# Unread bfloat16 products at TensorE's waits in a fused decoder layer

## The edit

A helper issues n products whose result is never read: 125 rows of the bfloat16 identity (128 columns) against 125 x 512 of `pick`, into bank 2. It is called ahead of the waits of the levels (2 products each, for the batch before, so not in the first batch's levels) and of six places of the cross attention (2, 2 in each of four rounds, 4, 2 in each of four rounds, 2).

```diff
             w = Waits(e)
 
+            def keep_warm(b, n):
+
+                if b >= 0:
+                    w.wait_ge(*out_v.at(b, "r1"))
+                    w.wait_ge(*con_a.at(0, "pick"))
+                    for _ in range(n):
+                        e.matmul(banks[2], ident_bf[0:KH, :], pick[0:KH].rearrange("p n k -> p (n k)")[:, 0:512], start=True, stop=True)
+
...
                     else:
+                        keep_warm(b - 1, 2)
                         w.wait_ge(*(lev_v if n < 7 else lev_a).at(b, f"c{n - 1}"))
...
                 yield T + 3.0
+                keep_warm(b, 2)
                 w.wait_ge(*x_a.at(b, "x1T"))
...
                     w.wait_ge(*con_v.at(0, "drop"))
+                    keep_warm(b, 2)
                     for u in range(2):
...
                 yield T + 21.0
+                keep_warm(b, 4)
                 w.wait_ge(*x_v.at(b, "lo"))
...
                     yield T + 22.5 + 4.0 * m
+                    keep_warm(b, 2)
                     w.wait_ge(*x_a.at(b, "mT"))
...
                 yield T + 38.5
+                keep_warm(b, 2)
                 w.wait_ge(*x_a.at(b, "e7"))
```

## The program it belongs to

```python
x = layernorm(x + gla(x))                       # 4 heads, scan over positions
#   S = exp(g)[..., None] * S + k[..., None] * v[..., None, :];  o = q @ S
x = layernorm(x + cross_attention(x, ctx, mask))  # softmax(Q K^T / 4) V, then W_o
x = layernorm(x + moe(x))                       # shared + sum over top 2 of 8 experts
```

## Baseline

| what | before |
|---|---|
| median of the times | 1067.97 us |
| the profiled execution: its own time | 1064.75 us |
| its span, first to last instruction | 1062.9 us |
| TensorE busy (products) | 755.8 us, 71% |
| VectorE / ScalarE / GpSimd busy | 545.4 / 395.9 / 279.5 us |
| mean granted TensorE clock | 0.711 |
| chain that ended last | PE 50%, DVE 25%, ACT 14%, issue 4%, POOL 4% |

### One profiled run, no edit

How to read it: one execution, slowest core, us unless ns; L and a number is a source line. 1 busy time by engine, 2 the same in 40 slices (tenths; PEclk the granted TensorE clock), 3 DMA queues, 4 the chain that set the end, 5 groups by cost and what they waited for, 6 DMA issues and landing times.

```text
span 1062.9 us, 19520 instructions
## 1 busy us (share of the span) xinstructions
PE 755.8 (71%) x7664; PEld 493.7 (46%) x7690; DVE 545.4 (51%) x1441; ACT 395.9 (37%) x844; POOL 279.5 (26%) x260
## 2 busy tenths in 40 slices
PE   0375586687777777777777886565789899999900
PEld 0153354444544444444444554333578566666600
DVE  4765636645554654663662633613665333333357
ACT  0547154154254244334334222454224344443300
POOL 3131310310310220130130020195056122222264
PEclk9986656656556556656656656655899999999955
DMA  5530000000000000000000000860012111112134
GB/s 200 161 132 1 1 2 1 2 1 1 1 2 1 1 2 1 1 2 1 1 2 1 2 2 1 308 225 5 1 65 101 40 61 61 56 56 61 46 114 133
DMA packets 39876, 49.27 MB, mean 46 GB/s; under 512 B 5649, under 2 KB 31983, under 8 KB 39788
## 3 DMA queue, kind: packets, MB, share of 16 engines
q1 hardware_dynamic: 34796, 37.51, 10.7%
q0 software_dynamic: 3072, 8.39, 2.5%
q10 hardware_dynamic: 1920, 2.13, 0.6%
HBM read 31.51 MB, written 16.52 MB: 45 GB/s over the span
## 4 chain that ended last, share of the span: by engine, by line
PE 50%; DVE 25%; ACT 14%; issue 4%; POOL 4%; DMA 2%; ACTq 0%; POOLq 0%; SPq 0%; DVEq 0%
PE psum L886 9%; PE psum L908 5%; PE psum L762 3%; ACT early L984 3%; PE psum L728 2%; PE psum L773 2%; PE psum L778 2%; PE psum L832 2%; PE psum L692 2%; PE psum L846 2%; PE psum L662 2%; POOL early L499 2%; POOL early L525 2%; DVE late L1491 2%; DVE early L1401 2%
## 5 line engine op out<-in xcount | busy, mean ns | idle before, releaser
L886 PE MATMUL psum<-early,late 128*128 x449 | 103.3, 379 | 2.8 <-issue 1.9
L468 POOL TENSOR_TENSOR early<-early 128x256 f32<-128x256 f32 x56 | 48.0, 857 | 185.9 <-PE psum L662 137.3
L515 POOL TENSOR_TENSOR late<-late 128x512 bf16<-128x512 f32 x39 | 42.5, 1090 | 145.5 <-ACT late L1199 145.5
L762 PE MATMUL psum<-late 32*77 32x256 f32 x256 | 71.1, 646 | 8.3 <-ACT late L1119 7.3
L886 PEld LDWEIGHTS psum<-early,late 128*128 128x128 bf16 x468 | 45.8, 98 | 48.5 <-issue 2.5
L1677 DVE TENSOR_TENSOR late<-late,psum 128x512 f32<-128x512 f32 x39 | 26.9, 690 | 70.3 <-PE psum L886 67.3
L493 POOL TENSOR_TENSOR x<-x,late 128x512 f32<-128x512 f32 x8 | 9.3, 1159 | 192.0 <-ACT late L1105 192.0
L908 PE MATMUL psum<-early,late 128*128 x468 | 57.3, 273 | 0.0
L1437 DVE SCALAR_TENSOR_TENSOR early<-psum,st,early 128x512 f32<-128x512 f32 x16 | 12.0, 750 | 87.6 <-PE psum L692 78.1
L454 POOL TENSOR_TENSOR early<-x,early 128x512 f32<-128x512 f32 x40 | 52.3, 1331 | 6.8 <-DMA x<-in_x 6.8
L477 POOL TENSOR_TENSOR early<-early 128x512 f32<-128x512 f32 x16 | 17.5, 1091 | 137.3 <-DVE early L1437 137.3
(11 more groups left out here) (279 smaller groups left out, 1747.0 us busy)
## 6 DMA issues: line engine op xcount, KB each, us to landing
x_slots<-zeros SPq DMA_DIRECT2D x1, 4992.0 KB, 21.7
late<-x_slots SPq DMA_DIRECT2D x39, 128.0 KB, 2.2
y_slots<-late SPq DMA_DIRECT2D x39, 128.0 KB, 1.7
early<-in_w1T SPq DMA_DIRECT2D x8, 512.0 KB, 10.5
early<-in_w3T SPq DMA_DIRECT2D x8, 512.0 KB, 10.3
early<-in_w2T SPq DMA_DIRECT2D x8, 512.0 KB, 10.5
x<-in_x SPq DMA_DIRECT2D x8, 256.0 KB, 9.2
out<-late SPq DMA_DIRECT2D x16, 128.0 KB, 2.6
```

The costliest lines, as they stand in the source:

```text
L468: e.tensor_tensor(Kv[:, :, :, 0], Kv[:, :, :, 0], F_[:, :, :, 1:2].to_broadcast([P, DC, nb, h]), ALU.mult).then_inc(*lev_g.of(b, f"k{n}"))
L515: e.tensor_tensor(tl_r[k % 2], h_r[k % 2], th_r[k % 2], ALU.subtract).then_inc(*th_g.of(k, "lo"))
L762: e.matmul(banks[6 + k][0:S2, u * L:(u + 1) * L], xkz[32 * g:32 * g + 32, c, b, u, :], xq[32 * g:32 * g + 32, c, :], start=u == 0, stop=False)
L886: mm = e.matmul(bank[:], xx[:, d, :], w_part(expert + 1, half, part, d * F, F), start=pi == 0 and d == 0, stop=pi == 2 and d == DC - 1)
```

## On the chip

New time over old: 0.9741, so faster.

The kernel with the change takes 1040.07 us (median of 4 runs, 1036.39 to 1043.62) against 1068.19 us before (median of 4 as well). The ratio is 0.9741 with a 95% interval of 0.9705 to 0.9777: faster by 2.6%. The execution that was profiled took 1043.62 us, the slowest of the four, with a span of 1041.8 us.

A forecast was written before the change was run, and what follows sets the result against it. The prediction took no engine as full around the change: a chain of waits passes from TensorE to VectorE and ScalarE and back. It summed 1068 + 31 - 20 to about 1078 us, range 1030 to 1098 us.

The forecast's parts named there:

- a cost of the unread products in TensorE's queue: Levels and cross attention: unread pairs lengthen TensorE's queue, 4.5 us a batch, about 31 us over seven batches.
- five pairs a batch on the path: Four pairs from 296.8 to 305 us, one before a level's scores at 287.4 us: 4.5 us a batch.
- Waits that were already met: TensorE's queue: products stand before a wait whether it is met or not; they cost nothing only where TensorE idles.
- the term of the clock: Query projection and scores: earlier rise, clock held some microseconds longer; gain 2.5 us a batch, 20 us in all.
- The other side: High clock held through scores, exponentials' products and value products: 9 us gained against 4 a batch, about 1035 us; faster 0.44.
- the value products of 77 rows that stay at 0.50: Cross attention before the change: TensorE's clock stays low under 7 us of dense products on 77 rows.

## Review

### Why the prediction was wrong

The forecast was 1078 us, slower, with chances of 0.48 for slower and 0.44 for faster; the measured time is 1040.07 us, 28 us faster. It weighed a cost of the unread products in TensorE's queue, where they come mostly in pairs (31 us), against a gain from a higher clock (20 us). Added up these give 1079 us, and the 20 us count eight batches where the 31 us count seven; neither changes the outcome.

**The main cause of the measured time** is TensorE's clock during the value products of the cross attention and what follows them. Before, these ran at 0.50 (1.2 GHz); after, at 1.00 (2.4 GHz) in six of the eight batches. In the third batch the value products and the sums went from 3.64 us each to 1.93 and 1.91 us, and the stretch from them to the output projection from 20.45 to 15.55 us, 4.9 us less. Over the first seven batches these stretches became 28.0 us shorter, the rounds of shifted scores ahead of them 4.7 us longer. With only the unread products ahead of these rounds and of the value products left in (10 of 38 a batch) the kernel took 1044.17 us; with only the 28 others it took 1056.92 us. One execution shows both sides: with the unread products on 32 columns of the array the same stretch took 20.24 us in the batch where the clock was low, and 15.54 to 15.55 us in four where it was high.

**The cost was sized too low.** The prediction counted five pairs a batch on the path, four of them at the shifted scores, 4.5 us, 31 us in all. With products of 64 rows in the same places, which did not lift the clock in the rounds of shifted scores, these rounds alone took 5.5 us a batch more in six batches and 7.5 us in the seventh, 40 us. That the whole kernel was then 30 us slower than the one before, close to the 31, is chance: its clock still gave back 8.5 us at the value products and 2.2 us at the scores. Waits that were already met hid nothing, as the prediction said. After the change the rounds cost 1.58 us in the third batch instead, because the clock rises half way through them and gives back the rest.

**The step that failed is the term of the clock**: "I estimate 2.5 us a batch, 20 us in all". In the third batch it measured 3.9 us in the rounds of shifted scores (26.88 us with products of 64 rows and the clock low nearly throughout, 22.98 us after) and 4.9 us in the value products, 8.8 us in all. The prediction had looked for the gain at the query projection and the scores. There the clock did rise, and gave little; the windows of the scores in the third batch, before and then after (of the busy times TensorE's alone: us, busy, PEclk, DMA share, GB/s):

```profile
284.00:298.00 14.00, 7.12 (x216) 0.50 0.01 2
```

```profile
284.00:298.00 14.00, 10.40 (x246) 0.99 0.01 2
```

With the clock at 0.99 instead of 0.50 in these 14 us, and with the unread products added among them, the stretch of the scores is 0.34 us shorter. Without such products a higher clock goes with about 1 us there, though no run tests this by itself: in the kernel before, the scores took 20.85 us in the second batch, at a mean clock of 0.66, and 21.87 us in the third, at 0.58. The chain that ended last runs mostly through VectorE there, which takes the maxima and folds the gates: of the 12.8 us from 284.0 to 296.8 us some 9 are VectorE's and 3.0 TensorE's (start, us, engine, line):

```profile
285.31 0.82 PE psum L737 x2
286.13 1.32 PE psum L741 x8
287.45 0.83 PE psum L662 x53
...
290.66 1.20 DVE st L1229
...
291.88 1.21 DVE st L1231
```

Behind the exponentials it is the other way round. The chain before has the value products, sums, transposes and projections of TensorE one after the other from 318.2 to 330.3 us, 12.1 us without a wait, all but the last 2 us at the low clock:

```profile
318.21 3.64 PE psum L773 x32
321.85 3.41 PE psum L778 x32
325.26 0.97 PE psum L588 x8
326.23 2.24 PE psum L692 x10
```

After the change the same work takes 7.2 us, from 322.27 us; that is the whole 4.9 us. So the high clock took 4.9 of 12.1 us away where TensorE itself is the chain, and little where VectorE mostly is. That these dense products at 0.50 were the place to look could be read from the trace of before.

**The other side was named, and its sum came out nearly.** The prediction's way to a faster kernel was that the pairs hold the high clock through the scores, the shifted scores and the value products, with 9 us a batch of gain against 4 us of pairs and about 1035 us (over seven batches 1033). The gain was 8.8 us against about 5.5 us in the third batch, and the time 1040 us. But the clock was not held: in that batch it was at 0.51 from 298 to 308 us, high from 308 to 318 us, at 0.52 from 318 to 320 us, and up again just ahead of the value products. And in the first batch nothing was gained there, so the nearness of the sum is in part luck. What failed was the judgement that it was the less likely case. The one observation that the prediction gives against it is the value products of 77 rows that stay at 0.50 although they are dense; but that only shows that this work does not lift the clock by itself, not how long it keeps a clock that is already up. After the change, with the rise just ahead of them, the same products ran at 1.00 to their end and the projections behind them too. With the unread products of 64 rows the clock also rose ahead of them and fell again half way (1.98 us for the value products, 3.65 us for the sums); what made that difference is not shown. The Trainium skill, page "TensorE: Matmul & The Clock Gate", section "What's actually happening", says that "the default state is throttled, and activity releases the throttle"; the traces agree that the clock follows the work ahead of it (with only the pairs of the shifted scores and of the value products left in it is 0.50 from 312 to 314 us and 1.00 from 316 us, behind the last pair), and 7 us of dense value products at 0.50 before show that not all work did lift it.

**A shift of the queue without the clock is ruled out**: with products of 64 rows their places and number were the same, and the kernel was 57.5 us slower than the kernel after, at a mean clock of 0.726 instead of 0.803.

**What stays open**: why the pair ahead of the value products and the pairs ahead of the rounds of shifted scores are both needed (the first alone gave 1061.55 us, the others alone 1069.03 us, both together 1044.17 us). The traces show that in the third batch the clock had not risen in either case when the value products began; not why. Open too is why the clock was low at the value products of the first and the eighth batch after the change, and what the 28 other products add to the ten: alone they brought 11 us, on top of the ten 4 us by the medians, and there the times overlap. Nor was it looked into why the first query projection starts 3.3 us later.

### What to carry to other kernels

Cut the timeline into stretches and ask of each whether TensorE is the chain there; such a stretch returns the most for a higher clock, and a mean clock says little: a kernel at 0.745, with unread products only ahead of the shifted scores and the value products, took 1044 us, one at 0.773, with all the others, 1057 us. Unread products are paid at the low clock wherever the wait they stand before is already met (5.5 us a batch here), so it is better to have few of them, close ahead of the dense stretch that is to run fast: ten of 38 brought 23 of the 28 us. Too few did not do: the last pair alone lifted the clock for that stretch in one batch of seven. Whether the clock will answer is better tried with a variant than argued: the same products with 64 rows instead of 125 turned a gain of 28 us into a loss of 30 us.

### What the runs showed of the hardware that was not expected

Products on 32 columns of the array lifted the clock as those on 128 did (mean 0.806 and 0.803), while products of 64 rows instead of 125, as long in the queue, did not lift it in the rounds of shifted scores (mean 0.726). The rise also hit and missed from batch to batch: after the change the stretch from the value products to the output projection took 21.13 us in the first batch and 15.55 us in the five behind it; with the products on 32 columns it took 15.54 to 15.55 us in four batches and 20.24 us in one between them, and with only the pair ahead of the value products one batch of seven gained 4.5 us and the others nothing of the kind.
